# Graph layer: lanes of the even runs turned by two, three one-hot pieces ahead of the branch, the opening reordered

**Trace summary.** The page is one execution under the profiler, slowest core; times in us unless marked ns, Lnnn a source line. Parts: engine busy times, 40 slices in busy tenths (PEclk is TensorE's granted clock), DMA queues, the critical chain, the costliest instruction groups (busy, mean ns, idle before and its releaser), DMA issues. The chain is left out here.

```text
span 1185.5 us, 52295 instructions
## 1 busy us (share of the span) xinstructions
PE 1063.7 (90%) x21321; PEld 962.6 (81%) x21321; DVE 945.7 (80%) x2190; ACT 765.5 (65%) x1827; POOL 520.3 (44%) x502
## 2 busy tenths in 40 slices
PE   1848989988878849999999999999999999999996
PEld 1838888878778739888889889889988899898885
DVE  7899999999999875777777777777777777777774
ACT  0312333332111129989999989999999999898994
POOL 3000000000000047776666667676677777676650
PEclk9978989989989759999999999999999999999998
DMA  9202323221143025443444443444444444444430
GB/s 119 81 32 95 125 78 116 95 91 50 50 130 94 3 70 122 119 120 111 111 111 112 114 110 111 111 111 111 111 114 113 112 111 111 111 112 110 111 84 19
DMA packets 122443, 116.29 MB, mean 98 GB/s; under 512 B 36442, under 2 KB 105047, under 8 KB 122134
## 3 DMA queue, kind: packets, MB, share of 16 engines
q1 hardware_dynamic: 96700, 64.96, 19.3%
q0 software_dynamic: 23024, 47.31, 15.5%
q10 hardware_dynamic: 2490, 0.67, 0.3%
HBM read 89.79 MB, written 23.10 MB: 95 GB/s over the span
## 5 line engine op out<-in xcount | busy, mean ns | idle before, releaser
L1306 PE MATMUL slot<-big 32*128 32x384 bf16 x7925 | 721.4, 323 | 9.2 <-DVE big L963 7.6
L587 ACT ACTIVATE big<-slot 128x384 bf16<-128x384 f32 x1600 | 662.9, 497 | 85.2 <-PE slot L1306 76.5
L1319 PE MATMUL acc<-big 32*128 32x385 bf16 x6400 | 689.6, 323 | 1.0 <-issue 0.8
L1306 PEld LDWEIGHTS slot<-big 32*128 32x128 bf16 x7925 | 471.6, 92 | 62.6 <-issue 11.3
L653 POOL DMA_INDIRECT big<-x,dst_at x400 | 427.9, 1070 | 187.7 <-issue 100.9
L1319 PEld LDWEIGHTS acc<-big 32*128 32x128 bf16 x6400 | 436.0, 93 | 22.3 <-issue 3.1
L1332 PE MATMUL acc<-big 32*128 32x385 bf16 x1600 | 352.1, 322 | 0.1
L975 DVE TENSOR_TENSOR big<-col_lo,iota_lo 128x512 bf16<-128x512 f16 x400 | 150.4, 418 | 160.3 <-PE acc L1319 151.5
L1344 PE MATMUL acc<-big 32*128 32x385 bf16 x600 | 192.8, 321 | 0.0
L647 POOL MEMSET big<- 128x8 bf16 x4 | 0.2, 100 | 412.8 <-issue 412.8
L963 DVE TENSOR_SCALAR big<-big,iota_k 128x2048 bf16<-128x2048 f16 (+8 forms) x225 | 160.2, 733 | 5.1 <-DMA big<-rows 3.8
(11 more groups left out here) (150 smaller groups left out, 832.7 us busy)
## 6 DMA issues: line engine op xcount, KB each, us to landing
big<-rows SPq DMA_DIRECT2D x100, 128.0 KB
x<-big SPq DMA_DIRECT2D x24, 384.0 KB, 2.6
big<-x,dst_at POOLq DMA_INDIRECT x400
big<-in_x SPq DMA_DIRECT2D x24, 256.0 KB, 3.1
base<-big SPq DMA_DIRECT2D x24, 256.0 KB, 2.5
big<-in_x SPq DMA_DIRECT2D x48, 128.0 KB
big<-base SPq DMA_DIRECT2D x48, 128.0 KB
out<-big SPq DMA_DIRECT2D x48, 128.0 KB
```

The lines of the kernel that those rows point to most:

```text
L587: act.activation(xg[R % NX][:, i, 0:F3], slot[i // 2][:, i % 2, 0:F3], ACT.Copy).then_inc(s["xg_ready"], 1)
L1306: ins = nc.tensor.matmul(slot[lane // 2][:, lane % 2, 0:F3], W[q % NW_][rows, hot_at(g, k), :], xwin[rows, WIN_AT[g] + k, :], start=k == 0 ...
L1319: ins = nc.tensor.matmul(acc[lane][:, 0:F3 + 1], l_of(R, i)[rows, :], xg[R % NX][rows, i, 0:F3 + 1], start=r == 0 and i == 0, stop=last an ...
```

**Starting point.**

| | before |
|---|---|
| median of 3 runs, us | 1187.7 |
| lowest and highest, us | 1186.47, 1189.11 |
| the profiled execution's own time, us | 1187.18 |
| its span in the trace, us | 1185.5 |
| TensorE matmul busy | 90% |
| VectorE busy | 80% |
| ScalarE busy | 65% |
| GpSimd busy | 44% |

**Reference program.**

```python
h_self = x @ W_lin + b_lin
messages = x[col] @ W_msg + b_msg
msg_sum = segment_sum(messages, row, num_segments=n_nodes)
counts = segment_sum(ones, row, num_segments=n_nodes)
h_agg = msg_sum / maximum(counts, 1.0)[:, None]
h = relu(concatenate([h_self, h_agg], axis=1) @ W_upd + b_upd)
out = layernorm(x + h)
```

**Change tried.** The four chunks of a run go to lanes 2, 3, 0, 1 where the run's number is even, and to 0, 1, 2, 3 where it is odd, in the loads of the windows, the rows in memory, and the order of the add. The first quad's broadcast rows (`brow[0]`) have a buffer of their own, are loaded before the last bins are made, and three of nine pieces of the first quad's `W` are made ahead of the branch; TensorE waits for the pieces one by one in the first quad. In the opening the first edges are loaded ahead of `dst_rows`, the turned table is laid out by a GpSimd copy from a small iota, the first one-hot tiles are made ahead of the reductions over `dst_rows`, and their counting and eviction come ahead of the folding of the weights. `prepare` is split in two, `edge_blocks` being its first part.

```diff
+    def chunk_of(g, lane):
+        return 4 * g + (lane ^ 2 if g % 2 == 0 else lane)
...
+        first_rows = sb("first_rows", [P, RUNS * P], f16)
...
-        brow = [shaped(two.take(RUNS * P, f16), "p (h g n) -> p g h n", h=4, n=SL) for _ in range(NB)]
+        brow = [shaped(a, "p (h g n) -> p g h n", h=4, n=SL) for a in (first_rows, two.take(RUNS * P, f16))]
...
         def l_of(R, i):
+            i = chunk_of(ORDER[R % RUNS], i) % 4
             return L[R // 2 % NL][:, R % 2, i // 2, :, i % 2]
...
-            sp.dma_start(dst_rows, dst.rearrange("(c e) -> c e", e=EC)).then_inc(s["dst_rows_loaded"], 16)
...
             load_edges(0)
+            sp.dma_start(dst_rows, dst.rearrange("(c e) -> c e", e=EC)).then_inc(s["dst_rows_loaded"], 16)
...
-            sp.wait_ge(s["T_made"], U)
             sp.wait_ge(s["rows_stored"], 16 * NROWS)
             for lane in range(4):
                 load_brow(0, lane)
+            sp.wait_ge(s["T_made"], U)
...
+            take_R(0)
             act.wait_ge(s["wT_made"], 1)
...
-            take_R(0)
             take_xT(0)
...
-            pool.iota(raw_rot[:, :, :, :], [[-STEP, ROTS], [1, SL], [0, 2]], base=STEP * SL, channel_multiplier=0).then_inc(s["tables_set"], 1)
...
+            pool.iota(raw_rot, [[0, STEP + 1], [1, SL], [0, 2]], base=0, channel_multiplier=0).then_inc(s["tables_set"], 1)
+            pool.wait_ge(s["tables_set"], 7)
+            turned = bass.AP(tensor=raw_rot.tensor, offset=raw_rot.offset, ap=[list(raw_rot.ap[0]), [2 * STEP, ROTS], [1, 2 * SL]])
+            nc.gpsimd.tensor_copy(iota_rot[:, :, :, :].rearrange("p o n j -> p o (n j)"), turned).then_inc(s["tables_set"], 1)
...
-            dve.wait_ge(s["tables_set"], 7)
-            mark(nc.vector.tensor_single_scalar(raw_rot[:, :, :, :], raw_rot[:, :, :, :], SL - 1, ALU.bitwise_and))
-            n = mark(nc.vector.tensor_single_scalar(raw_k, raw_k, SL - 1, ALU.bitwise_and))
-            after(n)
-            nc.vector.tensor_copy(iota_rot[:, :, :, :].rearrange("p o n j -> p (o n j)"), raw_rot[:, :, :, :].rearrange("p o s j -> p (o s j)"))
+            dve.wait_ge(s["tables_set"], 1)
             nc.vector.tensor_copy(iota2h, raw_2h)
...
+            blocks = edge_blocks(0, CS)
+            after(blocks)
+            test_hi(0)
             dve.wait_ge(s["consts_set"], 5)
             nc.vector.tensor_copy(ident16[:, :], ident[:, :])
             nc.vector.tensor_copy(tri16[:, :], tri_f[:, :]).then_inc(s["iota_cast"], 1)
+            test_hi(1)
             dve.wait_ge(s["dst_rows_loaded"], 16)
...
-            prepare(0, CS)
-            test_hi(0)
-            test_hi(1)
+            prepare(0, CS, blocks)
...
                 if SLABS[k][1] <= CP:
-                    nc.vector.tensor_copy(dm16[0:H, here, :].rearrange("h (i g) n -> h i g n", i=4),
-                                          b[:, :, 1, :].rearrange("h (g i) n -> h i g n", i=4)).then_inc(s["dm_ready"], 1)
+                    to, of = dm16[0:H, here, :].rearrange("h (i g) n -> h i g n", i=4), b[:, :, 1, :].rearrange("h (g i) n -> h i g n", i=4)
+                    even = SLABS[k][0] // 4 % 2
+                    nc.vector.tensor_copy(to[:, :, 1 - even::2, :], of[:, :, 1 - even::2, :])
+                    nc.vector.tensor_copy(to[:, 0:2, even::2, :], of[:, 2:4, even::2, :])
+                    nc.vector.tensor_copy(to[:, 2:4, even::2, :], of[:, 0:2, even::2, :]).then_inc(s["dm_ready"], 1)
...
+            dve.wait_ge(s["T_made"], U - 1)
+            for k in range(2):
+                hot_windows(0, k)
             decode(NSL - 1)
+            hot_windows(0, 2)
             spill_values(NSL - 1)
...
-                for k in range(NK):
+                for k in range(3, NK):
                     hot_windows(0, k)
...
+            pe.wait_ge(s["iota_cast"], 2)
+            count_before(0)
             pe.wait_ge(s["consts_set"], 5)
             pe.wait_ge(s["weights_loaded"], 96)
...
                 def gather_step(R, lane, k):
                     q, g = R // RUNS, ORDER[R % RUNS]
-                    c = 4 * g + lane
-                    if k == 0 and R % RUNS == 0 and lane == 0:
-                        pe.wait_ge(s["W_ready"], q + 1)
+                    c = chunk_of(g, lane)
+                    if q == 0 and k >= known[0]:
+                        known[0] = k + 1
+                        pe.wait_ge(s["W_ready"], k + 1)
+                    if q > 0 and k == 0 and R % RUNS == 0 and lane == 0:
+                        pe.wait_ge(s["W_ready"], NK * (q + 1))
```

More of the change, by code:

```diff
@@ L151, in gnn_program @@
         T_sl = [shaped(a, "p (c v n) -> p c v n", v=2, n=SL) for a in (T_both[:, 0:CS * 2 * SL], T_both[:, CS * 2 * SL:])]
-        raw_rot = shaped(T_both.bitcast(i32)[:, 0:ROTS * 2 * SL], "p (o s j) -> p o s j", o=ROTS, s=SL)
+        raw_rot = T_both.bitcast(i32)[:, 0:(STEP + 1) * 2 * SL]
         iota2h = shaped(one_b.take(2 * H, f16), "p (h j) -> p h j", j=2)
@@ L364, in load_window @@
             def load_window(c):
-                g, lane, n = c // 4, c % 4, n_win(c)
+                g, n = c // 4, n_win(c)
+                lane = next(z for z in range(4) if chunk_of(g, z) == c)
                 low = sp.value_load(low_i[0:1, c:c + 1], min_val=0, max_val=N - 1)
@@ L413, in at_run @@
                     sp.wait_ge(s["aggregated"], q * RUNS + r)
-                sp.wait_ge(s["W_ready"], 1)
+                sp.wait_ge(s["W_ready"], NK)
                 load_brow(1, 0)
@@ L430, in fast @@
                             at_run(q, 8 + lane)
-                            sp.wait_ge(s["W_ready"], q + 1)
+                            sp.wait_ge(s["W_ready"], NK * (q + 1))
                             load_brow(q + 2, lane)
@@ L630, in _ @@
                                pattern=[[1, P]], channel_multiplier=-1).then_inc(s["consts_set"], 1)
+            pool.iota(raw_lo, [[1, P], [0, 2]], base=1, channel_multiplier=0).then_inc(s["tables_set"], 1)
+            pool.iota(raw_k, [[0, NK]], base=0, channel_multiplier=1).then_inc(s["tables_set"], 1)
+            pool.iota(raw_w, [[SL, NK]], base=1, channel_multiplier=0).then_inc(s["tables_set"], 1)
+            pool.iota(raw_deep, [[1, Q * DEEP]], base=1, channel_multiplier=0).then_inc(s["tables_set"], 1)
+            pool.iota(raw_p, [[0, 1]], base=N, channel_multiplier=1).then_inc(s["tables_set"], 1)
+            pool.iota(raw_rot, [[0, STEP + 1], [1, SL], [0, 2]], base=0, channel_multiplier=0).then_inc(s["tables_set"], 1)
+            pool.wait_ge(s["tables_set"], 7)
+            turned = bass.AP(tensor=raw_rot.tensor, offset=raw_rot.offset, ap=[list(raw_rot.ap[0]), [2 * STEP, ROTS], [1, 2 * SL]])
+            nc.gpsimd.tensor_copy(iota_rot[:, :, :, :].rearrange("p o n j -> p o (n j)"), turned).then_inc(s["tables_set"], 1)
             pool.wait_ge(s["iota_cast"], 2)
@@ L716, in _ @@
[L716 to L749, removed]
+            dve.wait_ge(s["tables_set"], 1)
+            nc.vector.tensor_copy(iota2h, raw_2h)
@@ L751, in prepare, with edge_blocks @@
+            def edge_blocks(c0, c1):
                 for k in range(c0 // CS, c1 // CS):
                     dve.wait_ge(edges_loaded[k], 32 if k < NS - 1 else 64)
+                here = slice(c0, c1)
+                sv_, low7 = src_i[0:EP, here, :], m7[0:EP, 0:c1 - c0, :]
+                n = mark(nc.vector.tensor_single_scalar(low7, sv_, P - 1, ALU.bitwise_and))
+                nc.vector.memset(dupc[0:EP, here, 0:1], 0.0)
+                after(n)
+                return mark(nc.vector.tensor_tensor(hi[0:EP, here, :], sv_, low7, ALU.subtract))
@@ L753, in prepare @@
+            def prepare(c0, c1, blocks_made):
                 here, by_pair = slice(c0, c1), slice(c0 // 2, c1 // 2)
-                sv_, dv_, low7 = src_i[0:EP, here, :], dst_i[0:EP, here, :], m7[0:EP, 0:c1 - c0, :]
+                dv_, low7 = dst_i[0:EP, here, :], m7[0:EP, 0:c1 - c0, :]
                 hi_, dup_ = hi[0:EP, here, :], dupc[0:EP, here, :]
@@ L761, in pairs @@
                     return a.rearrange("p (u c) t -> p u c t", c=2)
-                n = mark(nc.vector.tensor_single_scalar(low7, sv_, P - 1, ALU.bitwise_and))
                 nc.vector.tensor_tensor(node(1), pairs(dv_), pairs(bc(lowm1[0:EP, here], T)), ALU.subtract)
-                nc.vector.memset(dup_[:, :, 0:1], 0.0)
-                after(n)
-                n = mark(nc.vector.tensor_tensor(hi_, sv_, low7, ALU.subtract))
                 nc.vector.tensor_scalar(node(0), pairs(low7), 1.0, None, ALU.add)
-                after(n)
+                after(blocks_made)
                 sums = mark(nc.vector.tensor_tensor(dup_[:, :, 1:T], hi_[:, :, 1:T], hi_[:, :, 0:T - 1], ALU.is_equal))
@@ L838, in route @@
                     dve.wait_ge(s["route_ready"], u)
-                k0 = mark(nc.vector.tensor_tensor(OHS[0:EP, :, :, :], spread2(col(s16), SL), tbl(iota_rot[0:EP, u % ROTS, :, :]), ALU.is_equal))
```

(81 more changed lines are left out.)

**Outcome.** Run time went down by 1.2%.

| | before | after |
|---|---|---|
| median, us | 1187.45 | 1173.62 |
| lowest and highest after, us | | 1170.42, 1176.55 |
| ratio after / before, 95% interval | | 0.9884 [0.9863, 0.9906] |
| the profiled execution's own time, us | 1187.18 | 1174.83 |
| its span in the trace, us | 1185.5 | 1173.1 |

The change takes 13.8 us off the median, 16.3 down to 11.2 by the interval. One of the six runs of the kernel before took 5886.85 us and has no part in the ratio. The last rows place the gain in this one pair of traces: 6.0 us are gained by the flag, 9.6 us by the first sums, 12.3 us by the last sums. So here the opening and the routing stage bring 6.0, the branch with the first quad 3.6, and 24 quads together 2.7 us.

What follows compares the result with a forecast made beforehand. Bounds: a serial VectorE opening, a VectorE-bound routing stage, then 25 TensorE-bound quads. Opening 5, routing -1, branch 3.5 and quads 8 sum to 15.5 us gained, so 1172 us, range 1164 to 1180.

Steps and rivals of the forecast that it cites:

- the branch itself: After the branch: earlier window tests and piecewise waits on TensorE were to gain 3.5 us, between 2.2 and 5 us.
- the lanes: In the 25 quads: fullest lane falls from 169 to 167 steps of 0.177 us, 8.9 us, taken as 8.
- VectorE's shorter opening: Serial opening on VectorE: starting near 8 us, its work ahead of the first product ends near 31 us, gaining about 5 us.
- The forecast loss of 1 us in the routing stage: VectorE's routing stage: three slabs copy their rows in three pieces instead of one, losing about 1 us.
- a head start of 5 us for the gathers: First quad after the branch: three of nine window tests made earlier and piecewise waits start TensorE's gathers some 5 us sooner.
- 2.2 us for the node tiles: After the branch: adds need the node tiles, whose making moves up only by the three tests, some 2.2 us.
- The rival for a slower kernel: Quads: one lane's queue head blocks the others, costing 0.6 us per quad, 15 us in all, 1195 us; slower: 0.03.

**Why the prediction was right, and where its steps were off.**

Forecast were 1172 us (1164 to 1180) and a clear gain; measured were 1173.62 us, 1.2% less than before. That the sum came so close is partly luck: the stretch up to the branch and the branch itself came out a little better than forecast, which offset the lanes, sized too large.

The main causes of the gain are three of about equal size: VectorE's shorter opening, TensorE's earlier start at the branch, and lanes that are loaded more evenly. The turn of the lanes alone took 4.6 us off (3.1 to 6.2 us), and the kernel with the turn and the new opening took 4.8 us less than that (with an uncertainty of about 2.7 us). The branch part brought the last 4.4 us (with about 3.4 us). The largest in the traces of the two kernels is VectorE's serial work ahead of the first product, shortened and overlapped: the product starts at 30.43 us instead of 36.24, and the lead is 6.0 us when the flag is known, of 12.4 us in all. The waits for the tables (5.99 us) and for the first eviction (2.13 us) and the two table passes (2.76 us) went; a wait of 4.86 us for the edges came. The forecast was 5 us, on the ground that the landing of the edges sets the start, and so it did.

The forecast loss of 1 us in the routing stage, for three copies instead of one, was too large. From first to last product the changed kernel takes 362.80 us, and without the turn of the lanes 362.43. The kernel before takes 362.87 us, and with the turn alone 363.44. So the copies cost 0.4 to 0.6 us there.

At the branch 3.5 us were forecast, between a head start of 5 us for the gathers and 2.2 us for the node tiles, on the ground that the adds need the node tiles. The size held: the lead grows from 6.0 to 9.6 us between the flag and the first sums, and with the branch part put back alone the kernel took 1178.01 us, 4.4 us more. The reason failed, so the size is luck. The first adds came 11.48 us sooner, nearly as much as the gathers (11.58 us); they did not wait for node tiles. The trace of the kernel before showed as much, where the node tiles were begun at 432.01 us and the first adds at 439.32 us. The 2.2 us were small too: the three tests made ahead took 2.94 us, and the node tiles moved 3.0 us nearer to the flag. The head start ran out later, where TensorE stood 1.93 us before a pair of chunks whose indirect DMA GpSimd starts only after the branch.

Where that stand was 3.08 us, with the lanes not turned, the granted clock read 0.57 from 448 to 452 us. Where it was 2.29 us, with every lane of a run filled up to the fullest, it read 0.64 there. The Trainium skill, "TensorE: Matmul & The Clock Gate", Part 1, says that a clock gate follows how busy the array has been; the trace agrees, with 3.08 and 2.29 us idle ahead of 0.57 and 0.64, and 1.93 us idle ahead of 1.00.

The mis-sized step is the lanes. Forecast were 8 us, from two lane steps (169 to 167 in the fullest lane) of 0.177 us in 25 quads, 8.9 us. Made alone, on the kernel before, the turn took 4.6 us off (3.1 to 6.2). Undone alone in the changed kernel it cost 5.7 us, with some 3.4 us of uncertainty, and 2.6 us of that arose in the traces by the first sums, together with the longer stand and the lower clock behind it. In the traces the 24 steady quads were 3.4 us shorter with the turn on the kernel before, and 0.9 us shorter with it in the changed kernel. So the direction was right and the size about half. What bounds a quad is not the fullest lane's total alone.

Fuller lanes cost nothing by their number of matmuls: with 15 more matmuls per quad, every lane at 83 gathers, the kernel took 1179.71 us, as much as 1179.23 us with the turn merely undone. Part of a quad belongs to the evictions: with them 109 ns shorter the kernel took 1157.07 us, 0.8 us less per quad, a gain found in the three smallest runs, which had lasted 1.48 to 1.52 us, hardly more than four evictions. But the evictions do not hide the missing half. With short ones the turn was worth 3.2 us (1157.07 against 1160.30 us), no more than with full ones.

What does hold it back stays open. Two readings come from the program, and no run separates them. Each run's adds wait for all four lanes, so a lane's work must be level run by run and not only in the total. And ScalarE evicts the lanes of a run in the order 0 to 3, while the turn moves the fullest lane of a run from the last place to the second, so two evictions queue behind it where none did. The run lengths show only that the turn shortens the run of chunks 40 to 43 (2.08 to 1.94 us) but hardly that of chunks 48 to 51 (2.10 to 2.08), though both have one lane with one gather more.

The rival for a slower kernel, a lane's head that blocks the others for 0.6 us per quad, did not come: with the turn the steady quads together got shorter in both pairs of traces.

**What to carry to other kernels.**

When work is dealt to parallel lanes that meet at every step, don't take the fullest lane's total for what a better balance brings, and look at the time of each step in the trace: here the total said 8.9 us and the chip gave 4.6. Before starting one engine sooner, list every stream that it will consume in that stretch and when each starts; a head start of 5.6 us lost 1.9 us of it before loads that still began behind the branch. And a fixed serial opening, small beside the kernel, can bring as much as a change to its long main stage, because what follows moves with it: 5.8 us sooner at the first product were 6.0 us at the flag.

**What was not expected of the hardware.**

A stand of 3.08 us of TensorE cost more than itself, since the clock behind it read 0.57 from 448 to 452 us, with 64 matmuls instead of 105. A stand of 2.29 us in another run was followed by 0.64 and 70 matmuls, one of 1.93 us by 1.00. And 676 lane matmuls per quad took the same time as 661 (29.13 against 29.15 us), so at this load the issue of matmuls and weight loads, 4,641 and 4,631 in 200 us, was not yet the limit.
